# Padding behind each expert, unrolled expert blocks and a reordered middle stage in a decoder layer with routed experts

### What does this kernel compute?

```python
x = x + attn(layernorm(x), ...)                      # latent attention, 16 heads, causal
x = x + xattn(ctx, ctx, layernorm(x), taps, D, 8)    # per head: outer product of ctx rows, long convolution, product with q
x = x + ffn(layernorm(x), gate_w, w13, w2, sw13, sw2)

# ffn, on 2048 tokens: 16 experts of inner width 176, the best 6 of each token, and a shared expert
scores = softmax(x @ gate_w.T)
topk_w, topk_ids = top_k(scores, 6)
topk_w = topk_w / (topk_w.sum(-1, keepdims=True) + 1e-20)
out = sum over experts e of combine[:, e] * (silu(x @ w13_e_gate.T) * (x @ w13_e_up.T)) @ w2_e.T
out = out + swiglu(x, sw13, sw2)
```

### What does the change do?

Routed rows are no longer cleared as a whole. Each expert's region gets 128 rows more, and once the counts of rows are known, 128 pad rows are written behind each expert's last row, at an address from a register; only the second output array and the dump rows are cleared, before the batch loop. The block table is made inside the last step of the middle stage. All blocks are unrolled and the experts and first rows are loaded into registers eight at a time. The gate's exponent moves from GpSimd (a power of e) to ScalarE's Exp with its own sum. VectorE adds slots 4 to 7 to slots 0 to 3, and TensorE sums five slots, not nine. The finished tile goes to a buffer of its own. Row names are made on VectorE, the turned q has another bank, the order within a step differs, and the last matmul of `contract` reads all 128 partitions.

```diff
-REGION = TOKENS
-ROWS = (E + 1) * REGION
+REGION = TOKENS + P
+ROWS = E * REGION + P
+SUMMED = (0, 1, 2, 3, SLOTS - 1)
...
-            loops = (NBLK - 2 - AHEAD) // AHEAD
-            for s in range(AHEAD):
+            for s in range(NBLK + 2):
                 step(some(s), some(s - 1), some(s - 2), some(s + 2))
-            with eng.Fori(0, loops) as k:
-                for o in range(AHEAD, 2 * AHEAD):
-                    step(block_in(k, o), block_in(k, o - 1), block_in(k, o - 2), block_in(k, o + 2))
...
+        def eight(eng, row, b, least, most):
+            return nc.values_load_multi_w_load_instructions(
+                row[0:1, b:min(b + 8, row.shape[1])], engines=[eng.engine], min_val=least, max_val=most,
+                skip_runtime_bounds_check_because="experts and rows are held to their ranges by minima")[1]
...
-                clear_rows(b)
...
-            sp.wait_ge(pad_row_made, 2)
-            clear_rows(0)
+            sp.wait_ge(zeros_made, 1)
+            sp.dma_start(acc_rows, pad_row[:, 0:D].unsqueeze(1).broadcast_to([P, (TOKENS + DUMP) // P, D])).then_inc(
+                rows_cleared, 16)
+            sp.dma_start(out_rows[TOKENS:TOKENS + DUMP, :], pad_row[:, 0:D]).then_inc(rows_cleared, 16)
...
-                sp.dma_start(out_heads[t.n], x3[t.p]).then_inc(out_stored[t.p], 16)
+                sp.dma_start(out_heads[t.n], out_sb).then_inc(out_stored, 16)
...
+            sp.wait_ge(ends_made, 1)
+            for e in range(0, E, 8):
+                for end in eight(sp, ends, e, 1, 1 + ROWS - P):
+                    sp.dma_start(xs[bass.ds(end, P), :], pad_row[:, :]).then_inc(rows_padded, 16)
+            sp.dma_start(xs[1 + E * REGION:1 + ROWS, :], pad_row[:, :]).then_inc(rows_padded, 16)
+            store_out(fixed(HS - 1))
+            sp.wait_ge(rows_padded, 16 * (E + 1))
...
-                g.tensor_tensor(g_exp[:, 0:E], euler[:, 0:1].broadcast_to([P, E]), g_z[:, :],
-                                ALU.pow).then_inc(gate_exp, 1)
...
+                act.wait_ge(gate_max, t.n + 1)
+                a.activation(g_exp[:, 0:E], gates, ACT.Exp, bias=g_max[:, 0:1], accum_out=g_sum[:, 0:1]).then_inc(gate_exp, 1)
...
+            def pair_slots(t, lc):
+                dve.wait_ge(conv_taken, t.n * 4 + 2 * lc + 2)
+                v.tensor_tensor(z[lc][:, 0:4 * GP], z[lc][:, 0:4 * GP], z[lc][:, 4 * GP:8 * GP],
+                                ALU.add).then_inc(slots_paired, 1)
...
-                    dve.wait_ge(out_stored[t.p], t.half * 16)
+                wait(dve, out_made, t.n - 1)
                 v.tensor_tensor(x3[t.p], sums, x2_in[t.p], ALU.add).then_inc(x3_made, 1)
...
-                for s in range(SLOTS):
+                for s in SUMMED:
...
-                return mm(dst, hT_lo[0:DUP, o + P:o + 2 * P], wd_rest[0:DUP, cols], start=False, stop=end,
+                return mm(dst, hT_lo[:, o + P:o + 2 * P], wd_rest[:, cols], start=False, stop=end,
```

More of the change, by code:

```diff
@@ L205, in build @@
         t_cols = sb("t_cols", [P, 4])
-        table = sb("table", [1, 2 * P], I32)
+        ends = sb("ends", [1, E], I32)
+        experts = sb("experts", [1, NBLK], I32)
+        firsts = sb("firsts", [1, NBLK], I32)
         scratch = sb("scratch", [P, SCRATCH])
@@ L411, in all_steps, with all_blocks @@
             step(None, None, fixed(HS - 1), None)
-        def all_blocks(eng, step):
+        def all_blocks(step):
             def some(n):
-                return block_at(n) if 0 <= n < NBLK else None
-            loops = (NBLK - 2 - AHEAD) // AHEAD
-            for s in range(AHEAD):
+                return n if 0 <= n < NBLK else None
+            for s in range(NBLK + 2):
                 step(some(s), some(s - 1), some(s - 2), some(s + 2))
-            with eng.Fori(0, loops) as k:
-                for o in range(AHEAD, 2 * AHEAD):
-                    step(block_in(k, o), block_in(k, o - 1), block_in(k, o - 2), block_in(k, o + 2))
-            for s in range(AHEAD * (loops + 1), NBLK + 2):
-                step(some(s), some(s - 1), some(s - 2), some(s + 2))
+        def eight(eng, row, b, least, most):
+            return nc.values_load_multi_w_load_instructions(
+                row[0:1, b:min(b + 8, row.shape[1])], engines=[eng.engine], min_val=least, max_val=most,
+                skip_runtime_bounds_check_because="experts and rows are held to their ranges by minima")[1]
         @block.sync
@@ L526, in step, with load_block @@
                     load_toep(later(nx))
-                if sh:
+                if sh and not (isinstance(sh.n, int) and sh.n == HS - 1):
                     store_out(sh)
             all_steps(sp, step)
[L532 to L539, removed]
+            def load_block(b, first):
+                wait(sp, y_added[b % 2], (b // 2 - AHEAD // 2 + 1) * 16)
+                sp.dma_start(x_blk[b % AHEAD], xs[bass.ds(first, P), :]).then_inc(x_blk_loaded[b % AHEAD], 16)
+            sp.wait_ge(ends_made, 1)
[5 more added lines that the diff above has]
+            sp.wait_ge(rows_padded, 16 * (E + 1))
             for i in range(2):
                 sp.wait_ge(x_scattered[i], 16 * TOP * HS // 2)
[L542 to L549, removed]
+            sp.wait_ge(table_made, 2)
+            for b in range(0, NBLK, 8):
+                for i, first in enumerate(eight(sp, firsts, b, 1, 1 + ROWS - P)):
+                    load_block(b + i, first)
         @block.gpsimd
@@ L713, in _ @@
                      fixed(s - 2) if s > 1 else None, fixed(s + 1) if s < HS - 1 else None)
-            pool.wait_ge(rows_cleared, 16 * (B + 2))
-            for i in range(2):
-                pool.wait_ge(out_stored[i], 16 * HS // 2)
+            pool.wait_ge(rows_cleared, 16 * 2)
+            pool.wait_ge(out_stored, 16 * HS)
             for b in range(NBLK):
@@ L855, in silu_block @@
             def silu_block(b):
-                act.wait_ge(upb_done, b.n + 1)
-                a.activation(sil[b.m % 2], up_b[b.m % 2][:, 0:I], ACT.Silu).then_inc(silub_done, 1)
+                act.wait_ge(upb_done, b + 1)
+                a.activation(sil[b % 2], up_b[b % 2][:, 0:I], ACT.Silu).then_inc(silub_done, 1)
             def round_block_h(b):
-                o = b.m % 2 * 2 * P
-                act.wait_ge(hb_turned, b.n + 1)
-                a.copy(hT_hi[:, o:o + 2 * P], hb_b[b.m % 2][:, 0:2 * P]).then_inc(hb_hi_ready, 1)
+                o = b % 2 * 2 * P
+                act.wait_ge(hb_turned, b + 1)
+                a.copy(hT_hi[:, o:o + 2 * P], hb_b[b % 2][:, 0:2 * P]).then_inc(hb_hi_ready, 1)
             def round_block_x(b):
-                act.wait_ge(xb_turned, b.n + 1)
-                a.copy(xT_hi[b.m % 2][:, :, :],
-                       xb_b[b.m % 2][:, 0:D].rearrange("p (c n) -> p c n", c=DC)).then_inc(xb_hi_ready, 1)
+                act.wait_ge(xb_turned, b + 1)
+                a.copy(xT_hi[b % 2][:, :, :],
+                       xb_b[b % 2][:, 0:D].rearrange("p (c n) -> p c n", c=DC)).then_inc(xb_hi_ready, 1)
             def take_y(b):
[L870 to L874, removed]
+                act.wait_ge(downb_done, b + 1)
+                wait(act, y_added[b % 2], (b // 2 - 1) * 16)
+                a.copy(y_out[b % 4], yb_b[b % 2][:, 0:D]).then_inc(y_taken, 1)
             def block_step(cur, h, y, x):
-                if cur:
+                if cur is not None:
                     silu_block(cur)
-                if h:
+                if h is not None:
                     round_block_h(h)
-                if x:
+                if x is not None:
                     round_block_x(x)
-                if y:
+                if y is not None:
                     take_y(y)
-            round_block_x(block_at(0))
-            round_block_x(block_at(1))
-            all_blocks(act, block_step)
+            round_block_x(0)
+            round_block_x(1)
+            all_blocks(block_step)
         @block.vector
@@ L1083, in norm_x3, with name_rows @@
                                 ALU.mult).then_inc(x3_normed, 1)
+            def name_rows(t):
+                if not (isinstance(t.n, int) and t.n < 2):
+                    dve.wait_ge(x_scattered[t.p], t.half * 16 * TOP)
+                dve.wait_ge(ids_vec, t.n + 3)
+                v.tensor_copy(rows[t.p][:, D + E:ROW].bitcast(I32), token_ids[:, :]).then_inc(ids_made, 1)
+                dve.wait_ge(ids_made, t.n + 1)
+                v.tensor_scalar(token_ids[:, :], token_ids[:, :], float(HD), None, ALU.add).then_inc(ids_vec, 1)
             def rest_x3(t):
@@ L1143, in finish, with make_table @@
                 dve.wait_ge(down_done, t.n + 1)
-                v.tensor_tensor(x3[t.p], down_b[:, 0:D], x3[t.p], ALU.add).then_inc(out_made, 1)
+                wait(dve, out_stored, t.n * 16)
+                v.tensor_tensor(out_sb, down_b[:, 0:D], x3[t.p], ALU.add).then_inc(out_made, 1)
+            def make_table():
+                chain = Chain(dve, table_vec, 0)
+                dve.wait_ge(totals_done, 1)
```

(136 more changed lines are left out.)

152 lines of the change are left out of this document (40 added, 112 removed).

### What did one profiled run look like?

One profiled execution on the slowest core, in us unless ns is written; L12 is line 12 of the kernel. 1 busy time (PEld: TensorE's weight loads), 2 busy tenths in 40 slices (PEclk: granted clock), 3 DMA queues, 4 the chain that ended last, 5 costly groups with the idle time before them and its releaser, 6 DMA issues.

```text
span 947.6 us, 18729 instructions
## 1 busy us (share of the span) xinstructions
PE 763.6 (81%) x4584; PEld 646.6 (68%) x4600; DVE 484.6 (51%) x1579; ACT 329.7 (35%) x990; POOL 503.2 (53%) x528
## 2 busy tenths in 40 slices
PE   4999798898237879888888875988888888888880
PEld 3888787888226767777776764777777777777760
DVE  4887778677135544554465452444444444444430
ACT  3777667576101111111011010444444444444430
POOL 6544435444025767677778764355555555555560
PEclk9999999898658988898899795899999999999995
DMA  3587979879931212221322212455555555555555
GB/s 121 143 237 210 256 213 255 244 209 267 269 101 39 79 61 83 80 79 60 97 72 73 79 65 74 80 95 92 91 91 91 92 91 93 91 92 91 92 73 98
DMA packets 97532, 114.20 MB, mean 121 GB/s; under 512 B 7776, under 2 KB 91872, under 8 KB 97248
## 3 DMA queue, kind: packets, MB, share of 16 engines
q1 hardware_dynamic: 76640, 83.79, 31.5%
q0 software_dynamic: 20864, 30.08, 18.8%
HBM read 41.30 MB, written 74.64 MB: 122 GB/s over the span
## 4 chain that ended last, share of the span: by engine, by line
PE 40%; DMA 19%; POOL 12%; DVE 9%; issue 9%; SPq 4%; ACT 2%; DVEq 2%; POOLq 0%; ACTq 0%
DMA x_scratch<-scratch 10%; PE bank L1265 7%; DMA out_x<-scratch 6%; PE bank L1267 4%; PE bank L1266 4%; POOL g_exp L671 4%; POOL scratch L396 3%; PE bank L1493 3%; POOL routed_rows L687 3%; PE bank L1489 3%; PE bank L1484 2%; PE bank L1446 2%; DMA scratch<-in_x 2%; PE bank L1569 2%; PE bank L1437 2%
## 5 line engine op out<-in xcount | busy, mean ns | idle before, releaser
L722 POOL DMA_INDIRECT out_x<-scratch x56 | 86.7, 1549 | 101.0 <-ACT scratch L874 100.7
L1127 DVE SCALAR_TENSOR_TENSOR scratch<-scratch,bank 128x176 f32<-128x176 f32 x111 | 44.2, 398 | 187.9 <-ACT scratch L857 184.9
L1265 PE MATMUL bank<-wu_hi,xT_hi 128*128 (+1 forms) x286 | 110.4, 386 | 35.8 <-issue 20.4
L722 POOL DMA_INDIRECT routed_odd<-scratch x55 | 85.1, 1548 | 68.9 <-ACT scratch L874 68.9
L687 POOL DMA_INDIRECT routed_rows<-scratch,slots x96 | 95.8, 998 | 32.2 <-issue 31.9
L1265 PEld LDWEIGHTS bank<-wu_hi,xT_hi 128*128 128x128 f32 x286 | 55.3, 193 | 59.5 <-issue 57.8
L1267 PE MATMUL bank<-wu_hi,xT_lo 128*128 (+1 forms) x286 | 94.4, 330 | 0.0
L1266 PE MATMUL bank<-wu_lo,xT_hi 128*128 (+1 forms) x286 | 94.3, 330 | 0.0
L1446 PE MATMUL bank<-ident,scratch 128*128 128x128 f32 x576 | 90.2, 324 | 2.4 <-DVE scratch L1066 2.4
L1446 PEld LDWEIGHTS bank<-ident,scratch 128*128 128x128 f32 x576 | 84.6, 234 | 7.7 <-DVE scratch L1066 5.3
L774 ACT ACTIVATE scratch<-bank,nmax 128x128 f32<-128x128 f32 x256 | 71.7, 388 | 28.3 <-DVE nmax L967 27.9
(11 more groups left out here) (184 smaller groups left out, 1858.2 us busy)
## 6 DMA issues: line engine op xcount, KB each, us to landing
routed_rows<-pad_row SPq DMA_DIRECT2D x16, 2320.5 KB, 11.8
scratch<-routed_rows SPq DMA_DIRECT2D x111, 136.5 KB, 2.6
scratch<-in_w_up SPq DMA_DIRECT2D x16, 396.0 KB, 3.6
scratch<-in_w_dn SPq DMA_DIRECT2D x16, 288.0 KB, 4.2
scratch<-in_x SPq DMA_DIRECT2D x32, 128.0 KB, 2.1
scratch<-in_ctx_t SPq DMA_DIRECT2D x16, 192.0 KB, 2.4
routed_odd<-pad_row SPq DMA_DIRECT2D x1, 2176.0 KB, 20.7
scratch<-in_toep SPq DMA_DIRECT2D x16, 128.5 KB, 2.4
```

Source lines behind the costliest of these rows:

```text
L722: g.indirect_dma_start(acc if b % 2 else out_rows, bass.IndirectOffsetOnAxis(ap=ids, axis=0), y_out[b % 4], None, compute_op=ALU.add).then ...
L1265: mm(out_ap, s_hi, m_hi, start=first, stop=False, skip_group_check=True)
```

### How long did it take before?

| | us |
|---|---|
| time, median of 3 (947.94 to 950.16) | 949.85 |
| the profiled execution, time / span | 949.59 / 947.6 |
| TensorE busy in the span (81%) | 763.6 |
| GpSimd busy (53%), VectorE busy (51%), ScalarE busy (35%) | 503.2, 484.6, 329.7 |
| 0 to 240 us: TensorE busy | 207.58 |
| 0 to 240 us: VectorE waits for the load of x (L897) | 24.9 |
| two starts of make_x3 (L1073), one step apart | 437.03, 455.58 |
| first `up` matmul of the first and of the last block | 594.04, 915.66 |

### Did it help?

Faster: a run takes 1.8% less time than it did.

| | before | after |
|---|---|---|
| time, median (lowest to highest), us | 950.0 (947.94 to 950.28) | 932.65 (931.52 to 933.95) |
| ratio | | 0.9822 (0.9802 to 0.9843) |
| span of the profiled execution, us | 947.6 | 930.0 |
| first load of x2 on the chain (end of attention) | 271.5 | 231.2 |
| first and last make_x3 | 289.5, 561.0 | 252.2, 590.6 |

The kernel is faster by 1.8%, and the forecast of 823 us is missed by 110 us. (make_x3 is VectorE's addition that finishes a tile of the convolution, once in each step of the middle stage.) The marks cut the span into parts. The attention ends 40.3 us sooner. From there to the first block it took 322.5 us and takes 393.2, 70.7 more; 66.7 of these lie between the first and the last make_x3, where 15 steps took 271.6 us and take 338.3. From the first block to the end it took 353.6 us and takes 305.6, 48.0 less.

A forecast was written before the change was run, and what follows sets the result against it. The prediction took TensorE to bound most of the kernel, waiting in three places for something the change removes. Its terms, 15 + 25 + 48 + 6 + 33 = 127 us, gave 823 us, range 795 to 862.

The forecast's parts named there:

- the attention: First 240 us: with routed rows no longer cleared, VectorE's 24.9 us wait for loads of x shrinks; about 15 us back.
- the seam: Where the queue issued the last two clears, holding up loads and an x2 store: early issue and a shorter wait give 25 us.
- the block table: Between the stages: made inside the last step of the middle stage, it saves 6 us of the 10 there.
- the blocks: Blocks start 2.92 us apart, unrolled ones 2.63: unrolling throughout and registers by eight give 0.3 us a block, 33 us.
- the third term: Middle stage, 18.55 us a step: fewer slot sums, no power on GpSimd, no store wait; 3 us over 16 steps, 48 us.
- slot sums: TensorE in the middle stage: nine become five, four ninths of 90.2 us is 40 us in all, 2.5 us a step.
- The strongest way to the other side: Long unrolled programs of five engines starve for instructions: 1.2 us a block or 133 us, about 956 us; slower 0.03.
- Exp on ScalarE: Middle stage: ScalarE gains the exponent, with changes between Silu and Exp, in its idle time; no separate size given.

### Why was the prediction wrong?

The prediction summed five gains: 15 us in the attention, 25 us at the seam, 48 us in the middle stage, 6 us at the block table and 33 us in the blocks. It said 823 us, range 795 to 862; the kernel took 932.65 us.

**Main cause.** The step that failed was the third term, 48 us in the middle stage: TensorE's nine slot sums become five, GpSimd loses the power, VectorE no longer waits for the output store, and so each of 16 steps gets 3 us shorter. A step in the middle of the stage grew from 18.55 to 23.87 us, and the stage by 66.7 us between its first and last make_x3. The change also moved the turn of the next tile's q on TensorE ahead of the last convolution, the first slot sums and the gate. That turn needs a root that GpSimd made behind three scatters and a product, and these began only after the x3 that closes the step before. So TensorE stood 6.8 us a step. With the turn alone put back (on TensorE, ScalarE and VectorE) the step took 17.05 us and the kernel 841.7 us, 0.8816 of the kernel before (0.8778 to 0.8854), within the predicted range; the kernel after was at 0.9822. With only GpSimd's root moved ahead of the scatters the kernel took 877.3 us. The prediction had counted what each engine does in a step, and put the new order within a step at nothing, without a reason.

**The slot sums**, estimated at 2.5 us a step. In the changed kernel they bring nothing to the step: with nine sums back it stays at 23.9 us, 18 matmuls taking 2.01 us at a granted clock of 1.00 where ten took 2.13 at 0.50. With the turn late they are worth 1.04 us a step (264.9 against 249.3 us over 15 steps). The 2.5 was four ninths of a busy time, partly measured at the lower clock. So even without the long wait the stage's 15 steps give 22.3 us (271.6 to 249.3), not 48: 15.6 from the sums and 6.7 from everything else in the stage (271.6 to 264.9, with the late turn and nine sums). That is little, as before the change VectorE waited 46.8 us for output stores ahead of make_x3, and the power took 46.6 us of GpSimd. In the middle of the stage a step with the late turn and nine sums takes 18.2 us; the power and the wait for the store went away, and work on TensorE stood in their place on the chain, the slot sums first with 26% of it (372 to 430 us). These are single traces from two sets of runs.

**Attention and seam**, 15 and 25 us: right as a sum, 40.3 us, with luck in how it splits. VectorE's wait for x fell from 24.9 to 3.0 us in the first 240 us. The second-to-last batch's projection was taken at 241.5 us and is taken at 221.5, which makes 20.0 us for the attention and not 15. From there to the last batch's it took 27.9 us (to 269.4) and takes 7.6 (to 229.0), which makes 20.3 us for the seam and not 25.

**The block table**, 6 us sooner: wrong in sign. From the last make_x3 to the first block's `up` it took 33.0 us and takes 33.9. The table is indeed made in the shadow (its last copy is at 606.3 us), but what now ends last is the padding, which starts only once the counts are complete. From the kernel after, SyncE's issues (SPq is its queue), and the chain of waits behind them (start, us, what):

```profile
602.55 10.04 SPq L516 DMA_DIRECT2D routed_rows<-pad_row  x16
```

```profile
612.64 7.00 DMA routed_rows<-pad_row
619.65 0.70 SPq L409
620.53 2.02 DMA scratch<-routed_rows
```

SyncE needs 10 us to load the addresses and issue 16 writes, the last write 7 us to land, and the first block's load starts at 620.5 us. The last tile's shared expert runs beside the issues, until 612.8 us; beside the landing only the last tile's store runs. The clearing of all rows went away, but a part of its price came back there.

**The blocks**, 33 us: right in direction, too small, and for a reason that was misread. They come 2.456 us apart and not 2.907, 49.5 us less over 110. The prediction took the unrolled end of the kernel before (its last blocks, behind the loop), 2.63 us a block, for TensorE's own pace. In fact it held gaps: in the kernel after, TensorE does a block in 1.98 us when it waits for no DMA, and in 2.38 us with the matmul on 64 partitions put back. That matmul costs 0.40 us a block where registers are loaded by eight, and nothing where each block loads its own (2.61 us without it at the unrolled end of the kernel before, 2.63 with it); the register loads, if they are all that is left, cost 0.25 us beside it and 0.63 without it. The line that lets the last matmul read all partitions is not what did it: alone on the kernel before it changed nothing (ratio 1.0012, 0.9978 to 1.0047), and taken out of the changed kernel it left the blocks at 2.449 us. That leaves unrolling with registers by eight, which wasn't run alone; in the run with the 64-partition matmul put back the blocks have all of their gain without that line. The new limit is the adding DMAs. Each of the two arrays takes every second block, and GpSimd issues one only when the one before it on the same array has landed. Chain of waits of the kernel after:

```profile
741.73 3.85 DMA routed_odd<-scratch
...
745.62 0.70 issue
746.32 4.95 DMA routed_odd<-scratch
...
751.31 0.70 issue
752.01 4.07 DMA routed_odd<-scratch
```

About 4.2 us of landing and 0.7 us of issue make 4.9 us for two blocks, or 2.45 each. The chain of before ended with one such DMA:

```profile
922.47 0.72 issue
923.19 3.69 DMA out_x<-scratch
```

From it a bound of (0.72 + 3.69) / 2 = 2.2 us a block could have been worked out, and with it that the DMAs come next.

**The strongest way to the other side**, programs starving for instructions: there is no sign of it. Packets of the instruction queues grew only from 28 to 49, and the unrolled blocks are the faster ones.

**Exp on ScalarE**: its table loads are real, 1.28 us each and two a step, and lie in ScalarE's idle time: with them still in and the turn of q back in its place a step took 17.05 us. The Trainium skill, "ScalarE: Activation LUTs", section "What ACT_TABLE_LOAD costs", gives about 1283 ns for one, and the trace's mean is 1283 ns. The exponent was not put back on GpSimd in a run, so its own worth stays open.

### What carries over to other kernels?

Where several tiles are worked on in one step, the order on each engine is a part of the cost. Before a reordered step is priced by busy time, follow one round of the new order by hand: for each instruction that was moved forward, ask which engine makes its input, and what stands ahead of that in its queue. And when one limit of a loop is taken away, work out the next (in the blocks here, two DMA round trips in turn) before naming the gain. Last, what is left of work that used to be spread over an idle queue can stand on the critical chain once it is gathered at a barrier (the 16 padding writes).

### What did the runs show of the hardware?

- Less work on TensorE can come with a lower granted clock and take as long. In each step TensorE stood 6.8 us ahead of the turn of q, and in the step's second slot sums the clock was 0.50 (1.2 GHz): ten took 2.13 us, 0.213 each. With eighteen sums, after a stand of 6.9 us, the clock there was 1.00 (2.4 GHz): they took 2.01 us, 0.112 each.
- A normalising copy of 128x256 on VectorE took 1.58 us when it began together with a product of 1.48 us on GpSimd, and 0.42 us when GpSimd was scattering. The Trainium skill, "SBUF — State Buffer", section "Who interferes with whom", says that VectorE, in its two-port modes, and GpSimd share a pair of ports, which the one that issues first holds for a whole instruction. The trace fits that, as the copy ends just behind the product (442.75 + 1.58 against 442.69 + 1.48); that the copy runs in such a mode is not shown.
- A matmul on 64 partitions between ones on 128 starts 0.20 us after its forerunner and not 0.11, and the next one 0.30 us later and not 0.12 (0.46 us where register loads stand there too). The Trainium skill, "TensorEngine Tiling (Array Packing)", section "Key Properties", says that a change of tiling mode drains the engine; the timelines agree with that, but don't show that the gap is the drain.
- The same program, the kernel before, had medians of 939.0, 950.0 and 955.6 us in the three sets of runs, a spread nearly as large as the whole gain of the change (17.4 us).
